# Cross-attention: keys and values of all contexts in a stage of their own, and x turned two blocks ahead

**Trace summary.** One profiled execution on the slowest core, in us unless ns is written; L12 is line 12 of the kernel. 1 busy time (PEld: TensorE's weight loads), 2 busy tenths in 40 slices (PEclk: granted clock), 3 DMA queues, 4 the chain that ended last, 5 costly groups with the idle time before them and its releaser, 6 DMA issues. The chain is left out here.

```text
span 4033.7 us, 88927 instructions
## 1 busy us (share of the span) xinstructions
PE 3637.3 (90%) x37648; PEld 2923.1 (72%) x37648; DVE 2655.4 (66%) x4581; ACT 1614.0 (40%) x1921; POOL 761.0 (19%) x599
## 2 busy tenths in 40 slices
PE   6999999999999599999996999999999940299999
PEld 5777777777777477777775888887888840288887
DVE  3777777777777466767776555555666657666666
ACT  3333333333332233333332333335888865433332
POOL 1333333333333111111110000002112100022222
PEclk9999999999999799999997999999999975699999
DMA  2111111111111222222213333336888879755552
GB/s 79 39 39 50 39 39 39 50 39 39 39 39 31 91 67 70 72 66 84 69 59 110 135 140 149 145 122 237 306 310 304 304 311 417 312 209 215 207 206 76
DMA packets 165177, 539.87 MB, mean 134 GB/s; under 512 B 31329, under 2 KB 31329, under 8 KB 136417
## 3 DMA queue, kind: packets, MB, share of 16 engines
q1 hardware_dynamic: 164832, 534.85, 36.4%
HBM read 325.08 MB, written 209.72 MB: 133 GB/s over the span
## 5 line engine op out<-in xcount | busy, mean ns | idle before, releaser
L1887 PE MATMUL dn_acc<-ffn_wd_hi,dn_o_hi 128*128 128x512 f32 x768 | 299.9, 390 | 53.7 <-DVE dn_o_lo L1916 53.7
L1282 PE MATMUL ga_acc<-ffn_xt_hi,ffn_wg_hi 128*128 128x512 f32 x768 | 308.9, 402 | 0.6 <-DVE ffn_wg_lo L1365 0.6
L1514 PE MATMUL up_acc<-ffn_xt_hi,ffn_wu_hi 128*128 128x512 f32 x768 | 300.1, 391 | 6.8 <-PEq L1179 6.8
L522 POOL TENSOR_SCALAR_AFFINE_SELECT a_p_t<-a_p_t 128x1024 f32<-128x1024 f32 x128 | 200.2, 1586 | 553.1 <-ACT a_p_t L448 553.1
L1282 PE MATMUL ga_acc<-ffn_xt_hi,ffn_wg_lo 128*128 128x512 f32 x768 | 302.0, 393 | 0.0
L1282 PE MATMUL ga_acc<-ffn_xt_lo,ffn_wg_hi 128*128 128x512 f32 x768 | 301.5, 393 | 0.0
L1514 PE MATMUL up_acc<-ffn_xt_lo,ffn_wu_hi 128*128 128x512 f32 x768 | 299.9, 391 | 0.0
L1514 PE MATMUL up_acc<-ffn_xt_hi,ffn_wu_lo 128*128 128x512 f32 x768 | 299.7, 390 | 0.0
L1887 PE MATMUL dn_acc<-ffn_wd_lo,dn_o_hi 128*128 128x512 f32 x768 | 299.7, 390 | 0.0
L1887 PE MATMUL dn_acc<-ffn_wd_hi,dn_o_lo 128*128 128x512 f32 x768 | 299.6, 390 | 0.0
L1387 DVE TENSOR_REDUCE ffn_gate_max<-ga_stage 128x1 f32<-128x512 f32 x192 | 131.5, 685 | 232.5 <-ACT ga_stage L1321 232.5
(11 more groups left out here) (269 smaller groups left out, 9467.2 us busy)
## 6 DMA issues: line engine op xcount, KB each, us to landing
gate<-ga_stage SPq DMA_DIRECT2D x48, 1024.0 KB, 3.9
up_g_in<-gate SPq DMA_DIRECT2D x48, 1024.0 KB, 8.1
up<-up_stage SPq DMA_DIRECT2D x48, 1024.0 KB, 3.9
ffn_u_in<-up SPq DMA_DIRECT2D x48, 1024.0 KB, 19.5
ffn_u_in<-up SPq DMA_DIRECT2D x14, 3072.0 KB, 10.3
silu<-up_h_int SPq DMA_DIRECT2D x48, 512.0 KB, 4.8
silu_abs<-up_h_abs SPq DMA_DIRECT2D x48, 512.0 KB, 6.2
pt_h_abs<-silu_abs SPq DMA_DIRECT2D x48, 512.0 KB, 19.7
```

The lines of the kernel that those rows point to most:

```text
L522: nc.gpsimd.affine_select(out=keys, in_=keys, compare_op=ALU.is_ge, fill=0.0, base=(1 - g) * S, pattern=[[0, HG * K], [1, S]], channel_mul ...
L1282: mm = nc.tensor.matmul(acc[:, n % 4, :], w[:, k, j * P:(j + 1) * P], x[:, k, :], start=(k == 0 and m == 0), stop=(k == K - 1 and m == 2))
L1514: mm = nc.tensor.matmul(acc[:, n % 8, :], w[:, k, j * P:(j + 1) * P], x[:, k, :], start=(k == 0 and m == 0), stop=(k == K - 1 and m == 2))
L1887: mm = nc.tensor.matmul(acc[:, n % 4, :], o[:, n % 2, j, :], w[:, j, :], start=(j == 0 and m == 0), stop=(j == J - 1 and m == 2))
```

**Old kernel.**

| | us |
|---|---|
| time before, median of 3 runs (lowest, highest) | 4043.5 (4034.16, 4047.75) |
| the profiled execution's own time | 4035.37 |
| its span in the profile | 4033.7 |
| TensorE busy (PE) | 3637.3, 90% |
| VectorE busy (DVE) | 2655.4, 66% |
| ScalarE busy (ACT) | 1614.0, 40% |
| GpSimd busy (POOL) | 761.0, 19% |

**Computes.**

```python
# inputs_q (16, 512, 512), inputs_kv (16, 77, 512), 8 heads of 64
q = _split_heads(inputs_q @ Wq + bq, H)
k = _split_heads(inputs_kv @ Wk + bk, H)
v = _split_heads(inputs_kv @ Wv + bv, H)
scores = jnp.einsum('bhtd,bhTd->bhtT', q, k) * scale
scores = jnp.where(attention_mask[:, None, :, :], scores, -large_k)
probs = jax.nn.softmax(scores, axis=-1)
summed = jnp.einsum('bhtT,bhTd->bhtd', probs, v)
...                              # heads merged, rows without any context zeroed
return summed @ Wo + bo          # then x = _layernorm(x + this)
```

**Patch.** Keys and values of all 16 contexts are now computed in the stage that splits the weights, and stay in SBUF (`k_all`, `v_all`). The contexts come in four groups of four. Keys are projected in their turned form, with the weights as the stationary operand and 4 x 78 = 312 context columns of a group moving (4 x 12 matmuls a group); values as before, 12 matmuls a context. That stage also turns x of blocks 0 and 1 and projects q of block 0 and the first half of q of block 1. In the blocks x is turned two blocks ahead, and one q projection of 12 matmuls stands in each tile: parts 2 and 3 of block b+1 in tiles 0 and 1, parts 0 and 1 of block b+2 in tiles 2 and 3. VectorE subtracts the second low half of x ahead of the residual sum of the tile before. TensorE's and SyncE's programs of the blocks are written out instead of looped over two blocks. Cut to its core:

```diff
--- before.py
+++ after.py
-        c_in = sb("c_in", [P, K, CP])
-        m_in = sb("m_in", [P, 4, C], U8)
...
-        k_t = [sb(f"k_t{u}", [P, K, C]) for u in range(2)]
-        v_n = [sb(f"v_n{u}", [C, XH, HD]) for u in range(2)]
+        k_all, v_all = sb("k_all", [P, K, NB, C]), sb("v_all", [C, NB, XH, HD])
...
+        def turn_x(pe, c, k):
+            if k == 0:
+                pe.wait_ge(x_loaded, c * 16 + 16)
+            if k < 2:
+                wait(pe, s["q_done"], c * 4 - 1 + k)
+            else:
+                pe.wait_ge(s["xt_lo_done"], c * 4 + k - 1)
+            for t in range(4):
+                mm = nc.tensor.transpose(wide[:, k % 2, t * P:(t + 1) * P], x_in[:, t, k * P:(k + 1) * P], ident[:, :])
+            mm.then_inc(s["x_turned"], 1)
+
+        def project_q(pe, c, f):
+            if f < 2:
+                pe.wait_ge(s["xt_lo_done"], c * 4 + 4)
+            else:
+                pe.wait_ge(s["q_done"], c * 4 + f - 1)
+            for k in range(K):
+                for n, (a, x) in enumerate(((wq[0], xt_hi), (wq[0], xt_lo), (wq[1], xt_hi))):
+                    mm = nc.tensor.matmul(wide[:, f % 2, :], a[:, k, f * P:(f + 1) * P], x[:, k, :],
+                                          start=(k == 0 and n == 0), stop=(k == K - 1 and n == 2))
+            mm.then_inc(s["q_mm"], 1)
...
+        with ExitStack() as first:
+            raw = first.enter_context(nc.sbuf_tensor("x_raw", [P, 2, K, D], F32))
+            c_in = first.enter_context(nc.sbuf_tensor("x_c_in", [P, 2, K, 4, CP], F32))
+            c_hi = first.enter_context(nc.sbuf_tensor("x_c_hi", [P, 2, K, 4, CP], F32R))
+            c_lo = first.enter_context(nc.sbuf_tensor("x_c_lo", [P, 2, K, 4, CP], F32R))
+            k_acc = first.enter_context(nc.psum_tensor("x_k_acc", [P, 2, 512], F32))
+            v_acc = first.enter_context(nc.psum_tensor("x_v_acc", [P, 2, 512], F32))
...
+            JOBS = [(w[1], wk), (w[2], wv), (w[0], wq), (w[3], wo)]
+            WK, WV, WQ, WO = 1, 2, 3, 4
+            G = NB // 4
+            block = first.enter_context(nc.Block())
+            @block.sync
+            def _(sp):
+                def load_w(n):
+                    if n >= 2:
+                        sp.wait_ge(w_lo_done, n - 1)
+                    sp.dma_start(raw[:, n % 2, :, :], JOBS[n][0]).then_inc(w_loaded[n % 2], 16)
+
+                def load_c(g):
+                    if g >= 2:
+                        sp.wait_ge(c_lo_done, g - 1)
+                    sp.dma_start(c_in[:, g % 2, :, :, :], ctx_t[g]).then_inc(c_loaded[g % 2], 16)
+
+                load_w(0)
+                load_c(0)
+                load_w(1)
+                sp.dma_start(bk_c[:, :], bk).then_inc(s["consts_loaded"], 16)
+                sp.dma_start(bq_c[:, :], bq).then_inc(s["consts_loaded"], 16)
+                sp.dma_start(bv_b[:, :], bv).then_inc(s["consts_loaded"], 16)
+                sp.dma_start(bo_b[:, :], bo).then_inc(s["consts_loaded"], 16)
+                fetch_x(sp, 0)
+                load_w(2)
+                load_c(1)
+                fetch_m(sp, 0)
+                load_w(3)
+                fetch_x(sp, 1)
+                for g in range(2, G):
+                    load_c(g)
+            @block.tensor
+            def _(pe):
+                def project_k(g):
+                    pe.wait_ge(c_lo_done, g + 1)
+                    if g == 0:
+                        pe.wait_ge(w_lo_done, WK)
+                    for f in range(K):
+                        i = g * K + f
+                        if i >= 2:
+                            pe.wait_ge(k_done, i - 1)
+                        for k in range(K):
+                            for n, (a, x) in enumerate(((wk[0], c_hi), (wk[0], c_lo), (wk[1], c_hi))):
+                                mm = nc.tensor.matmul(k_acc[:, i % 2, 0:4 * CP], a[:, k, f * P:(f + 1) * P], x[:, g % 2, k, :, :].rearrange("p b c -> p (b c)"),
+                                                      start=(k == 0 and n == 0), stop=(k == K - 1 and n == 2))
+                        mm.then_inc(k_mm, 1)
+
+                def project_v(g):
+                    if g == 0:
+                        pe.wait_ge(w_lo_done, WV)
+                    for j in range(4):
+                        i = g * 4 + j
+                        if i >= 2:
+                            pe.wait_ge(v_done, i - 1)
+                        for k in range(K):
+                            for n, (x, a) in enumerate(((c_hi, wv[0]), (c_lo, wv[0]), (c_hi, wv[1]))):
+                                mm = nc.tensor.matmul(v_acc[0:C, i % 2, :], x[:, g % 2, k, j, 0:C], a[:, k, :],
+                                                      start=(k == 0 and n == 0), stop=(k == K - 1 and n == 2))
+                        mm.then_inc(v_mm, 1)
+
+                project_k(0)
+                turn_x(pe, 0, 0)
+                turn_x(pe, 0, 1)
+                project_v(0)
+                turn_x(pe, 0, 2)
+                turn_x(pe, 0, 3)
+                project_k(1)
+                pe.wait_ge(w_lo_done, WQ)
+                for f in range(K):
+                    project_q(pe, 0, f)
+                turn_x(pe, 1, 0)
+                project_v(1)
+                turn_x(pe, 1, 1)
+                project_k(2)
+                turn_x(pe, 1, 2)
+                turn_x(pe, 1, 3)
+                project_v(2)
+                project_q(pe, 1, 0)
+                project_k(3)
+                project_q(pe, 1, 1)
+                for g in range(4, G):
+                    project_v(g - 1)
+                    project_k(g)
+                project_v(G - 1)
...
+            @block.scalar
...
+                w_high(0)
+                c_high(0)
+                w_high(1)
+                act.wait_ge(s["consts_loaded"], 64)
+                act.wait_ge(s["bias_scaled"], 1)
+                k_out(0)
+                x_high(act, 0, 0)
+                x_high(act, 0, 1)
+                w_high(2)
+                c_high(1)
+                x_high(act, 0, 2)
+                x_high(act, 0, 3)
+                w_high(3)
+                k_out(1)
+                for f in range(K):
+                    q_out(act, 0, 0, f)
+                c_high(2)
+                x_high(act, 1, 0)
+                x_high(act, 1, 1)
+                k_out(2)
+                c_high(3)
+                x_high(act, 1, 2)
+                x_high(act, 1, 3)
+                q_out(act, 1, 1, 0)
+                k_out(3)
+                q_out(act, 1, 1, 1)
+                for g in range(4, G):
+                    c_high(g)
+                    k_out(g)
...
+            @block.vector
...
+                w_low(0)
+                c_low(0)
+                w_low(1)
+                dve.wait_ge(s["consts_loaded"], 64)
+                nc.vector.tensor_scalar(bq_c[:, :], bq_c[:, :], SCALE, None, ALU.mult).then_inc(s["bias_scaled"], 1)
+                x_low(dve, 0, 0)
+                x_low(dve, 0, 1)
+                w_low(2)
+                c_low(1)
+                v_out(0)
+                x_low(dve, 0, 2)
+                x_low(dve, 0, 3)
+                w_low(3)
+                mask_out(dve, 0, 0)
+                c_low(2)
+                x_low(dve, 1, 0)
+                v_out(1)
+                x_low(dve, 1, 1)
+                c_low(3)
+                x_low(dve, 1, 2)
+                x_low(dve, 1, 3)
+                v_out(2)
+                for g in range(4, G):
+                    c_low(g)
+                    v_out(g - 1)
+                v_out(G - 1)
...
+        def blocks(eng, emit):
+
+            emit(0, 0, True, True, True)
+            with eng.Fori(0, (NB - 4) // 2) as i:
+                emit(i * 2 + 1, 1, False, True, True)
+                emit(i * 2 + 2, 0, False, True, True)
+            emit(NB - 3, 1, False, True, True)
+            emit(NB - 2, 0, False, True, False)
+            emit(NB - 1, 1, False, False, False)
...
-            def prepare(c, t):
-
-                if t == 0:
-                    turn_x(c, 2)
-                    turn_x(c, 3)
-                elif t == 1:
-                    project_q(c, 0)
-                    project_k(c)
-                elif t == 2:
-                    project_q(c, 1)
-                    turn_k(c)
-                    project_q(c, 2)
-                    project_q(c, 3)
-                else:
-                    project_v(c)
...
-            pe.wait_ge(s["pool_consts"], 2)
-            turn_x(0, 0)
-            turn_x(0, 1)
-            for t in range(4):
-                prepare(0, t)
             scores(0, 0, 0, 0)
-
-            def emit(b, u, first, last):
+            for b in range(NB):
+                u, more, further = b % 2, b + 1 < NB, b + 2 < NB
                 for t in range(4):
                     n = b * 4 + t
-                    r = t % 2
-                    turn_p(n, r)
+                    turn_p(n, t % 2)
+                    if t == 2 and further:
+                        turn_x(pe, b + 2, 2)
```

(218 more changed lines are left out.)

80 lines of the change are left out of this document (3 added, 77 removed).

**Estimate beforehand.** TensorE was taken to bound the kernel in the blocks; 67 us added ahead of them less 101 us saved gives -34, taken as -32 for a slower ending: 4011 us, range 3994 to 4032.

**Effect.** Change in run time: -0.91%.

The changed kernel takes 4002.15 us (median of 4 runs, 3995.68 to 4006.1) against 4044.3 us before (4 runs): a ratio of 0.9909, with a 95% interval of 0.9888 to 0.9931, so 28 to 45 us less. The span of the profiled execution fell from 4033.7 to 3998.8 us.

A forecast was written before the change was run, and what follows sets the result against it.

The forecast's parts named there:

- TensorE bounds the blocks: In the blocks TensorE is busy 43.43 of 45.70 us; removing 7.6 us of work and waits leaves 38.1 us.
- the wait for the low half of x, put at 1.2 us: TensorE's wait in a block, 1.76 us in the window read, said to be less in neighbouring blocks, say 1.2.
- 1.1 us of new waits a block: In the blocks, VectorE's nearly full tile with two low halves and the mask adds 1.1 us: 39.2 us a block.
- Fourteen blocks save 6.5 us each, the fifteenth 10: 101 us: Saving in the blocks: 6.5 us in each of fourteen, 10 in the fifteenth with half its preparation gone, about 101 us.
- The 2 us for a slower ending: At the two last blocks: a slower ending turns the summed -34 us into -32.
- 92 us of TensorE work: Ahead of the blocks: values 44 us, keys 27, six query projections 17, eight turns 3.5.
- 9 us of low clock and waits: Ahead of the blocks: some 9 us for the low clock at the start and for waits.
- the first scores 67 us later: Start of the blocks: first scores move from 1396.54 to about 1464, 67 us later.
- Slower if the chain of VectorE and ScalarE set the pace in the thinner blocks: In the blocks: at 44.5 us each only 27 us return against 67 spent, about 4084 us; slower had chance 0.06.

**Why the prediction was right.**

The prediction put the changed kernel 32 us below the one before, and it measured 42 us less by the medians (28 to 45 by the interval), 37 us less in the two traces. The main cause of the gain is that keys and values left the blocks: with that alone, x still turned one block ahead and three q projections in one tile, the kernel took 4002.95 us, against 4002.15 us for the whole change and 4040 to 4044 us for the kernel before. The work is done again ahead of the blocks, but cheaper. The keys take 192 matmuls of 312 columns, 0.143 us apart, 27.5 us, where they took 16 x 2.75 = 44 us in the blocks, and they need no turning back (0.94 us a block with its wait). And part of it fills time in which TensorE had nothing to do: ahead of the blocks it was busy for 21.0 of 46.1 us before and for 94.4 of 108.1 us after, so 73.4 us of added work cost 61.9 us, against 99.0 us saved behind it. TensorE's program of the blocks is also written out now instead of looped. That was not run alone, but the kernel before shows no pause at the turn of its loop: the 2.27 us that TensorE idled in the 45.70 us read for the prediction are its waits for the low half of x (1.76) and for ScalarE (0.51).

- *TensorE bounds the blocks, which lose the key and value projections, the turning back of the keys and the waits around them.* The mechanism was right: the prediction subtracted 7.6 us from a block of 45.7 and got 38.1, and with the one new wait taken out, by converting the mask in tile 0, a block took 38.12 us. That it agrees to 0.02 us is partly luck. The 45.7 us were a window that ends 0.9 us short of the block's period (46.57 us there, 46.5 on the mean), and the wait for the low half of x, put at 1.2 us, was 1.76 us in that window and 19.7 / 13 = 1.5 us on the mean; in the two neighbouring blocks it was 0.9 and 2.0 us, so not less in both.
- *1.1 us of new waits a block, because VectorE's tile with two low halves and the mask is nearly full.* Right in place and size: TensorE waited 1.1 to 1.2 us in tile 3 for the next block's mask, which VectorE reaches last in tile 2. With the mask in tile 0 the wait was gone and the kernel took 3976.57 us, some 26 us less: 1.26 us a block, and the clock below. (In the traces cross-attention is 20.5 us shorter: 26.2 us up to the last block, less 5.7 us in the stretch behind it, where the granted clock was lower.)
- *Fourteen blocks save 6.5 us each, the fifteenth 10: 101 us.* The sum measured 99.0. The fourteen saved 46.51 - 39.96 = 6.55 us each on the mean, but by two errors that cancel. The block before is 46.5 us on the mean, not the 45.7 of the window read, which makes 11 us over fourteen blocks. And the blocks after take 39.96 us on the mean, not 39.2, which makes 11 us too: four of them take 40.9 to 41.0 us instead of 39.4, in which the granted clock fell, and block 0 takes 41.55 us; the prediction had no term for either. That the two cancel is luck. The fifteenth saved 7.4 us (46.69 to 39.33), not 10. The 2 us for a slower ending did not show: the last block up to the next part took 44.1 us in both.
- *92 us of TensorE work and 9 us of low clock and waits ahead of the blocks, the first scores 67 us later.* The work was right: matmuls of 312 columns started 0.14 us apart, as scaled from 512 columns, and from the first of them to the first scores it took 96.9 us. The 9 us were mis-sized: 4.9 us, which are about 2.3 us of low clock, 1.3 us of wait for VectorE's values and 1.2 us at the end of the stage. The prediction's own terms also add up to first scores at 1462.5 us, not 1464, so 1.5 us of the 67 came from no term. The first scores came 61.9 us later, counted from the first load of this part.
- *Slower if the chain of VectorE and ScalarE set the pace in the thinner blocks.* It does set the pace where a tile has no q projection: with keys and values ahead of the blocks but x still turned one block ahead, tile 3 had 1.1 us of wait for VectorE's probabilities, at 7.57 us. With a q projection in each tile, at 8.95 us the shortest, this wait does not occur in the steady blocks.

What each part is worth, by the traces: keys and values in the stage alone shorten cross-attention from 794.3 to 764.5 us. The two-blocks-ahead order brings it to 757.2 us, because it pays 7 us ahead of the blocks and gives much of its gain back as the wait for the mask; with the mask in tile 0 it was 736.7 us. (Whether the order with x turned one block ahead would also gain from an earlier mask was not tried.) The new order in turn needs the second low half ahead of the residual sum: with the half put back behind it the kernel took 4038.37 us, within the noise of the kernel before.

The loss from a wait can be larger than the wait. In the changed kernel a block with the clock down looks like this (TensorE's timeline):

```profile
1817.83 0.42 PE L1051 MATMUL x_score<-x_m_neg,identb 128*128 128x308 bf16 x2 [1.09 <-issue]
...
1820.90 0.63 PE L1082 MATMUL x_mix<-x_wo_hi,x_o_lo 128*128 128x512 f32 x1
1821.32 0.63 PE L1082 MATMUL x_mix<-x_wo_lo,x_o_hi 128*128 128x512 f32 x1
...
1824.21 0.39 PE L1082 MATMUL x_mix<-x_wo_hi,x_o_lo 128*128 128x512 f32 x1
1824.44 0.40 PE L1082 MATMUL x_mix<-x_wo_lo,x_o_hi 128*128 128x512 f32 x1
```

Some 2.3 us after a pause of 1.09 us has ended, at about 1820.2, the granted clock falls to its lower level, and the matmuls start 0.42 us apart until about 1823.5, then 0.23 us again; this block took 40.89 us instead of 39.38. Both spacings are those of 512 columns at the two levels: the Trainium skill, page "TensorE: Matmul & The Clock Gate", section "Back-to-back issue gap", has, for the gap of one matmul by itself, N / 1.2 ns at the lower level, by which 512 columns make an estimate of 427 ns, and the trace's 0.42 to 0.43 us meet it; at the upper level it has N / 2.4 + 2.5 ns, 216 ns for 512 columns, where the trace shows 0.23 us, and the measurement decides.

The kernel before had such a block as well, one of thirteen, after a wait of 1.99 us for the low half of x; it took 48.41 us (TensorE's timeline before, the eight turns of the probabilities at the full clock and then at the low one):

```profile
1912.60 1.03 PE L908 MATMUL x_turn<-ident,x_probs 128*77 128x128 f32 x8
...
1921.79 1.33 PE L835 MATMUL x_wide<-ident,x_x_in 128*128 128x128 f32 x8 [1.99 <-DVE x_xt_lo L1065]
1922.91 1.92 PE L908 MATMUL x_turn<-ident,x_probs 128*77 128x128 f32 x8
```

What stays open: why the same pause brings the clock down in some blocks and not in others. With a pause of 2.2 us in each block the clock fell in seven of thirteen, with 1.1 us (the changed kernel) in four of thirteen, and with neither (mask in tile 0) in none. But pauses alone do not decide it: in the kernel before they were 0.9 to 2.0 us in each block, and the clock fell in one of thirteen; with keys and values ahead of the blocks and x still turned one block ahead, TensorE paused 1.1 us in each block and in most up to 1.0 us once more, and it fell in none. How the gain of the stage splits between keys and values was not tried.

**What to carry to other kernels.**

Work that does not depend on the block can be collected ahead of the loop even on an engine that is already 95% busy, if there it fills time in which that engine had nothing to do, gets by with fewer columns (here 4 x 48 matmuls of 312 columns for the keys instead of 16 x 12 of 512 and the turns back) and no longer needs buffers and waits in the loop. When the bounding engine's tiles become thinner, count the other engine tile by tile: VectorE was 79% busy over the block and yet late by 1.1 us in one tile, and moving the mask's two operations, 0.8 us together, out of that tile was worth 26 us. And measure what a regular pause of TensorE of one or two microseconds costs before you put it down at its length: the clock fell behind it in four of thirteen blocks here and in seven with a longer one, though in none where x was still turned one block ahead, with as much pause a block.

**What the runs showed of the hardware.**

- The order of one subtraction and one sum on VectorE changed the time of the whole kernel by 36 us (4002.15 to 4038.37 us). In the traces the fourteen blocks are 40.4 us longer, of which 14 us are longer waits; the rest is TensorE at a granted clock of 1.2 GHz for up to 10 us (1575.5 to 1585.7) after a pause of 2.2 us in an otherwise busy block.
- A wait of TensorE for three semaphores (q, the mask, the shifted scores) can stand in the profile as "issue", with no releaser: 14.2 us of it in tile 3 after, all of which went when VectorE did the mask earlier.
- The length of a block without such pauses is steady to 0.03 us (38.10 to 38.13 us over thirteen blocks), so a block's period in one trace tells apart what the times of whole executions, which scatter by 0.25%, do not.
